# Products of constants on TensorE ahead of eleven events of the last cross attention and ahead of the experts

### What is the reference?

```python
x = _layernorm(x + _L0_attn_ref(x, W_qkv, W_o), axis=-1)            # causal, 16 heads of 8
x = _layernorm(x + _L0_xattn_ref(x, ctx, ctx, Wq, bq, ...), axis=-1)  # 77 context rows
x = _layernorm(x + _L0_ffn_ref(x, Wg, W1, b1, W2, b2), axis=-1)     # top 2 of 8 experts

# in the experts
probs = softmax(xf @ Wg); vals, idx = top_k(probs, 2)
pos = cumsum(one_hot(idx[:, k])) - 1 + counts; keep = pos < 256
h = gelu(xf @ W1[e] + b1[e]); ye = h @ W2[e] + b2[e]; out += combine[:, e] * ye
```

### Which lines change?

A token of TensorE's list may end in a star and a number. Ahead of such an event, once its bank is free, TensorE makes that many products of constants in the event's bank: the 128x128 identity in bf16 by 512 columns of constants. The event that follows overwrites the bank. Eleven events of batches 1, 2 and 3 are marked, with 69 products in all; the five of the last part are XV:3:0:0 with 7, XV:3:1:0 with 2, T:3:x:1 with 3, X2:3 with 10 and C:3 with 17. Ahead of the experts TensorE waits for two counts of a new semaphore, which the two indirect DMAs of the last batch's third send event raise from their issuing engine, and then makes 18 such products in the bank that tokens(0) fills next. Nothing else changes.

```diff
-O:3:s@M P:1:x@0 XM:2:1@M P:3:s@1 XE:2:0:0@2 XE:2:0:1@0 XE:2:0:2@2 XE:2:0:3@0 X2:1@M XV:2:0:0@O L:1@M X1:3@0 XE:2:1:0@1 XV:2:0:1 xq:3@M
-T:2:x:0@0 XE:2:1:1@1 XE:2:1:2@2 XE:2:1:3@0 C:1@M XV:2:1:0@O XV:2:1:1 T:2:x:1@M XU:3:0:0@0 O:2:x@M XU:3:0:1@1 XU:3:0:2@2 XU:3:1:0@0 P:2:x@M
-XU:3:1:1@1 XU:3:1:2@2 XM:3:0@M XE:3:0:0@0 X2:2@M XM:3:1@1 XE:3:0:1@2 XE:3:0:2@0 L:2@M XE:3:0:3@1 XV:3:0:0@O XE:3:1:0@0 XV:3:0:1 XE:3:1:1@1
-XE:3:1:2@0 C:2@M XE:3:1:3@2 T:3:x:0@0 XV:3:1:0@O XV:3:1:1 T:3:x:1@M O:3:x@M P:3:x@M X2:3@M L:3@M C:3@M
+O:3:s@M P:1:x@0 XM:2:1@M P:3:s@1 XE:2:0:0@2 XE:2:0:1@0 XE:2:0:2@2 XE:2:0:3@0 X2:1@M*5 XV:2:0:0@O L:1@M X1:3@0 XE:2:1:0@1 XV:2:0:1 xq:3@M
+T:2:x:0@0 XE:2:1:1@1 XE:2:1:2@2 XE:2:1:3@0 C:1@M*4 XV:2:1:0@O*3 XV:2:1:1 T:2:x:1@M*3 XU:3:0:0@0*2 O:2:x@M XU:3:0:1@1 XU:3:0:2@2 XU:3:1:0@0 P:2:x@M
+XU:3:1:1@1 XU:3:1:2@2 XM:3:0@M XE:3:0:0@0*13 X2:2@M XM:3:1@1 XE:3:0:1@2 XE:3:0:2@0 L:2@M XE:3:0:3@1 XV:3:0:0@O*7 XE:3:1:0@0 XV:3:0:1 XE:3:1:1@1
+XE:3:1:2@0 C:2@M XE:3:1:3@2 T:3:x:0@0 XV:3:1:0@O*2 XV:3:1:1 T:3:x:1@M*3 O:3:x@M P:3:x@M X2:3@M*10 L:3@M C:3@M*17
...
+            def idle(bank, count):
+
+                for _ in range(count):
+                    mm(bank, identb, c_bf[:, 0:4, :].rearrange("p k n -> p (k n)"))
+
             for what in SEQUENCE["PE"]:
                 name, b = what[0], what[1]
+                if what in IDLE:
+                    pe.wait_ge(masks_in, 16)
+                    wait_free(pe, what)
+                    idle(one_bank(what), IDLE[what])
...
             for k in BUFFERS:
                 pe.wait_ge(emptied[k], 1 + max(turn for place, turn in PLACES.values() if place == k))
+
+            pe.wait_ge(few_left, 2)
+            idle(p_d[0][:, 0, :], 18)
             tokens(0)
...
-                                              oob_is_err=False).then_inc(sent, 16)
+                                              oob_is_err=False, engine_sem=few_left if (b, n) == (B - 1, 2) else None).then_inc(sent, 16)
```

More of the change, by code:

```diff
@@ L114 @@
 BUFFERS = "012MO"
+IDLE = {}
 def _parse(text):
@@ L119, in _parse @@
     for token in text.split():
+        token, _, idle = token.partition("*")
         name, _, buffer = token.partition("@")
         name, *args = name.split(":")
-        events.append((tuple([name] + [int(v) if v.isdigit() else v for v in args]), buffer))
+        event = tuple([name] + [int(v) if v.isdigit() else v for v in args])
+        events.append((event, buffer))
+        if idle:
+            IDLE[event] = int(idle)
     return events
@@ L271, in decoder @@
         x2_out = sem("x2_out")
-        sent = sem("sent")
+        sent, few_left = sem("sent"), sem("few_left")
         slots_in = [sem(f"slots_in{k}") for k in range(NG)]
```

### What does the profiler show before the change?

The page is one execution under the profiler, slowest core; times in us unless marked ns, Lnnn a source line. Parts: engine busy times, 40 slices in busy tenths (PEclk is TensorE's granted clock), DMA queues, the critical chain, the costliest instruction groups (busy, mean ns, idle before and its releaser), DMA issues.

```text
span 341.3 us, 7736 instructions
## 1 busy us (share of the span) xinstructions
PE 254.2 (74%) x3034; PEld 149.2 (44%) x3034; DVE 217.2 (64%) x550; ACT 167.0 (49%) x246; POOL 133.1 (39%) x229
## 2 busy tenths in 40 slices
PE   2948799999999999999999676849843006999100
PEld 1515455555555664456444342433222005999100
DVE  0348897797998998986789746784434502443163
ACT  1501557676767777779895535115402001443015
POOL 8074710006650315020445724364253260255433
PEclk9985999999999999999999956575555555999755
DMA  7789460351125402733134342111001004000163
GB/s 177 222 213 202 134 154 23 102 161 54 42 66 145 126 13 76 206 88 98 37 100 143 94 154 61 49 37 44 9 24 31 7 13 127 15 34 38 41 244 123
DMA packets 32019, 31.78 MB, mean 93 GB/s; under 512 B 8537, under 2 KB 26506, under 8 KB 31728
## 3 DMA queue, kind: packets, MB, share of 16 engines
q1 hardware_dynamic: 29584, 27.32, 29.3%
q0 software_dynamic: 1536, 2.44, 2.1%
q10 hardware_dynamic: 864, 1.54, 1.3%
HBM read 15.79 MB, written 7.39 MB: 68 GB/s over the span
## 4 chain that ended last, share of the span: by engine, by line
PE 57%; DVE 11%; issue 9%; POOL 9%; DMA 7%; ACT 4%; SPq 1%; POOLq 0%; ACTq 0%; DVEq 0%
PE p_d L473 25%; PE p_out L473 17%; PE p_m L473 8%; POOL slots_d L1120 4%; DMA w_qkv<-in_w_qkv_t 2%; PE p_m L605 2%; ACT probs L732 2%; DVE pay L996 2%; DMA stack<-parts_k 1%; PE p_m L627 1%; SPq L379 1%; DMA probs_x<-y_d 1%; DVE fin_stats L1026 1%; PE p_d L605 1%; DMA slots_d<-pay,slot 1%
## 5 line engine op out<-in xcount | busy, mean ns | idle before, releaser
L732 ACT ACTIVATE probs<-p_d 128x1024 f32<-128x1024 f32 x80 | 80.3, 1026 | 25.6 <-PE p_d L473 25.3
L473 PE MATMUL p_d<-stack 64*128 64x384 bf16 (+3 forms) x512 | 67.4, 306 | 9.7 <-DVE negmax L938 3.2
L473 PE MATMUL p_d<-c_bf 64*128 64x128 bf16 (+1 forms) x1024 | 55.9, 206 | 0.0
L473 PEld LDWEIGHTS p_d<-c_bf 64*128 64x128 bf16 x1024 | 46.5, 96 | 13.4 <-issue 1.1
L1120 POOL DMA_INDIRECT slots_d<-pay,slot x32 | 31.7, 992 | 40.7 <-DVE slot L906 21.7
L938 DVE TENSOR_REDUCE negmax<-p_d 128x2 f32<-128x1024 f32 x32 | 38.8, 1222 | 11.9 <-PE p_d L473 11.4
L473 PE MATMUL p_out<-probs,v_s 128*32 128x256 f32 (+3 forms) x512 | 44.4, 442 | 0.0
L473 PEld LDWEIGHTS p_d<-stack 64*128 64x128 bf16 x512 | 25.3, 95 | 39.8 <-issue 10.9
L743 ACT ACTIVATE probs_x<-p_d 77x1024 f32<-77x1024 f32 x32 | 31.5, 1019 | 8.1 <-PE p_d L473 7.8
L940 DVE TENSOR_REDUCE negmax<-p_d 128x2 f32<-128x768 f32 x32 | 30.5, 954 | 6.1 <-PE p_d L473 5.5
L784 ACT ACTIVATE probs<-p_d,b 128x256 f32<-128x256 f32 x32 | 13.2, 470 | 37.6 <-PE p_d L473 37.6
(11 more groups left out here) (192 smaller groups left out, 424.9 us busy)
## 6 DMA issues: line engine op xcount, KB each, us to landing
stack<-in_w SPq DMA_DIRECT2D x16, 256.0 KB, 3.4
stack<-parts_q SPq DMA_DIRECT2D x24, 128.0 KB, 2.7
stack<-parts_k SPq DMA_DIRECT2D x24, 128.0 KB, 2.4
stack_xq<-parts_xq SPq DMA_DIRECT2D x24, 128.0 KB, 2.4
slots_d<-in_c_empty SPq DMA_DIRECT2D x4, 260.0 KB, 4.9
probs<-slots_d SPq DMA_DIRECT2D x4, 260.0 KB, 4.0
x_t<-in_x_t SPq DMA_DIRECT2D x4, 256.0 KB, 7.9
x_tok<-in_x SPq DMA_DIRECT2D x4, 256.0 KB, 3.1
```

Source lines behind the costliest of these rows:

```text
L473: return nc.tensor.matmul(dst, lhs, rhs, start=start, stop=stop)
L732: nc.scalar.activation(probs["s"][:, g % 2, u, :], two_banks(("E", b, g, u))[:].rearrange("p e n -> p (e n)"), ACT.Exp, scale=SCALE).then_ ...
```

### What were the times without the change?

| | before |
|---|---|
| device time, median of 3 runs | 345.59 us (343.32 to 347.55) |
| device time of the profiled execution | 343.22 us |
| span of the profile | 341.3 us |
| mean granted clock of TensorE over the span | 0.828 |
| PE busy | 254.2 us (74%), 3034 matmuls |
| DVE, ACT, POOL busy | 217.2, 167.0, 133.1 us |
| chain that ended last | PE 57%, DVE 11%, issue 9%, POOL 9%, DMA 7%, ACT 4% |

### What was expected?

Up to 245 us TensorE's products, mostly at the lower clock from 205 us, set much of the chain, then DVE, GpSimd's sends and DMAs. 2.2 + 3 + 1 - 1, about 5 us, takes 345.6 to 340.3 us, range 335 to 346.

### What happened to the run time?

The edit saved 3.7% of the run time.

The median falls from 346.03 us to 331.71 us (330.63 to 335.02); the ratio is 0.963, with a 95% interval of 0.9569 to 0.9691. The profiled execution took 331.73 us, its span is 329.8 us and its mean granted clock 0.927, against 0.828 before.

The account below looks back on a forecast made before the run.

Parts of the forecast that it names:

- The experts' first products: Start of the experts: eight passes of hidden fall from 3.62 to 1.73 us; with the token products about 2.2 us go.
- The 18 products ahead of them: Ahead of the experts: they need 4 to 8 us, mostly inside the 6.8 us wait, at worst 1.3 us over.
- The last batch's cross attention: 229.6 to 246 us: full clock would halve about 16 us of products; perhaps 4 us gained, 3 counted.
- The fear that the clock falls between added ones: Last cross attention: narrow products ran at 0.50 though TensorE was busy, so the clock may fall again; 3 us counted, not 4.
- Turning, projection and logits behind it: Behind the last cross attention: these give about 1 us.
- The 17 products ahead of C:3: Last count: they fit a 4.3 us wait at full clock (3.7 us), take up to 7.6 at the lower: minus 1.
- The 13 products ahead of the last batch's first exponents (XE:3:0:0): Last cross attention: if the clock stays low they outlast their wait by 2 to 3 us; about 350 us, slower 0.06.

### Why was the prediction wrong: a whole stretch at the lower clock lay ahead of where it began to count?

The main cause of the measured gain is that dense products in TensorE's waits keep it at its full clock through stretches whose own narrow products run at half of it. With the same products and waits but 8 columns in place of 512 the kernel took 346.12 us against 345.0 before (ratio 1.0042, interval 0.9995 to 1.0088), and 331.71 against 346.03 with the full width: nothing else of the change moves the time beyond that interval.

The step that failed: the prediction looked at the trace from 205 us on and, of the cross attention, counted only the products between 229.6 and 246 us of the last batch, 3 us of gain. The clock had fallen at 196.9 us, in a 2.00 us wait for the normalised tokens of batch 1, and TensorE ran at 0.50 up to 210.5 us although it was busy for 12.46 of those 13.60 us. These products (weights by values, logits, projection, turning) lie one behind the other on the chain that ended last, and behind them come the routing of batch 1 and GpSimd's sends. From the turned tokens to the end of that row they take 11.07 us before and 6.01 after. By times counted from the last event ahead of the first added product, the event C:1 (the count of batch 1's chosen experts) comes 5.9 us earlier. With the first five added products alone, 1.25 us of work inside that wait, the kernel took 338.89 us against 345.0, a ratio of 0.9802 (0.9651 to 0.9952), and its trace ends 5.95 us earlier by the same count. This term was missing from the sum, and it was the largest. The change itself pointed there: it marks five events that belong to batches 1 and 2 or open batch 3's cross attention, ahead of the last batch's exponents, and the prediction gave their 17 products neither a gain nor a cost.

The signs were in the profile. The page's line of the granted clock drops to 5 in its 24th slice, which begins at 196.2 us (40 slices of 8.53 us), and up to the experts the slices behind it are 5s, with a 6 and a 7 among them, beside PE digits of up to 9. A slice that is nearly all busy at half the clock is the thing to look for, and the account has to start where the 5s start.

The other terms, against what they measured in the trace, by the starts of events:

- The experts' first products: 2.2 us forecast, 1.9 measured (56.84 us from tokens(0) to the end of the span before, 54.92 after). The 18 products ahead of them ran from 268.35 to 274.04 us and the data came at 274.84 us, so they cost nothing, as forecast.
- The last batch's cross attention, from the turning of batch 2's normalised tokens (X2:2) to the last turning of batch 3's attention (T:3:x:1): 3 us forecast, 3.8 measured (17.08 us before, 13.31 after). The fear that the clock falls between added ones did not come true with all of them in place: it was 1.00 from 224 to 251.2 us. Its reason, that narrow products can run at the lower clock though TensorE is busy, was right: without the 12 products put among them the clock fell at 230 us and stayed at 0.50 to 246 us, and the ratio was 0.973 (0.9667 to 0.9793) beside 0.963 (0.9569 to 0.9691).
- Turning, projection and logits behind it: 1 us forecast, 2.4 measured (1.15 from T:3:x:1 to X2:3, the turning of the last normalised tokens, and 1.28 from there to the routing).
- The 17 products ahead of C:3, the last count: a loss of 1 us was forecast, and about 1 us was lost. They ran for 5.47 us, because the clock fell as they began, where the wait had been 4.28. VectorE had the chosen experts ready at 254.82 us, C:3 began at 256.59, and VectorE waited 1.00 us for it, which it does neither before the change nor in the two runs that kept only products of the first five marked events. The chain after the change runs through them (start, length, what):

```profile
251.29 5.54 PE p_m L481 x19
...
256.85 0.18 DVE tile_base L910
```

- The 13 products ahead of the last batch's first exponents (XE:3:0:0), which the prediction feared could outlast their wait: they took 4.65 us, and that event starts 1.3 us later than in the run that kept only the 17 products of the first five marked events (28.16 against 26.90 us by the same count). The next event, X2:2, starts no more than 0.1 us later (28.50 against 28.38): in that run it waits 0.83 us for the normalised tokens.

The terms that the sum had, 2.2 + 3 + 1 - 1, about 5 us, measured 1.9 + 3.8 + 2.4 - 1.1, or 7.0. What it did not have is the 5.9 us up to C:1, of which 0.4 are lost again up to X2:2, where GpSimd's sends and VectorE's maxima lie on the chain. Together that is 12.5 of the 12.7 us that the two traces differ by from that event on. With the first five products alone the stretch behind C:1 ran at 0.50 from 208.8 to 218.6 us, with all 17 of the first five marked events at 1.00 up to 221 us, and in both X2:2 starts at 28.38 us by the same count: the clock is worth nothing where another engine is waited for.

The Trainium skill, page "TensorE: Matmul & The Clock Gate", Part 1, says that the lower clock is the default state and that activity of TensorE releases it. By that rule the experts' first products had to gain, and the trace agrees (3.62 us for the first eight passes before, 1.99 after). That part of the Trainium skill goes by how busy the engine has been, and here being busy was not enough for 13.6 us: from 196.9 to 210.5 us TensorE is 92% busy (12.46 of 13.60 us) at 0.50. The same page of the Trainium skill, section "HAM oscillation", says that a wait can drop the clock so that the work behind it starts low; the fall at 196.9 us inside a wait shows that, and the fall at 230 us in the run without the 12 products among the last batch's value products, where no wait from 225 us on is longer than 0.5 us, shows that it can fall without a long wait just ahead.

What stays open: with the 12 added products left out that stand ahead of C:1, XV:2:1:0, T:2:x:1 and XU:3:0:0 the kernel took 334.85 us (ratio 0.9694, 0.9632 to 0.9756) against 0.963 (0.9569 to 0.9691) for the whole change, and the intervals overlap. With the first five places empty and all the rest left it took 341.37 us (0.9881, 0.9826 to 0.9936). Whether the early products also help the last batch keep its clock isn't settled by these. Nor is it settled what in the kernel's own products fails to bring the clock back, the part of the array they fill, their columns or their order. That they are fp32 is not enough: in the kernel before, the experts' first fp32 products, 128x128 by 256 columns, began at 0.50 and ran at 1.00 from 289 us on, with no added ones.

### What carries over to other kernels?

Read the granted clock beside the busy share, slice by slice, and begin the account at the first slice where it drops, not at the first mark of the change that looks large: a busy engine at half its clock is time on the path that no wait names. A few dense products inside a short wait can be worth several times their own length (1.25 us of them gave about 6 us here), but only where TensorE sets the pace of what follows. Count them at the lower clock when fitting them into a wait: the 17 ahead of the last count ran past theirs and cost 1 us. Where the kernel's own products are narrow, some dense ones between them can pay too, even in an engine that is not waiting: by the traces 12 of them were worth 2.4 us.

### What did the runs show of the hardware that was not expected?

- TensorE can be busy for a long time without being granted the full clock: 12.46 of 13.60 us at 0.50 in the kernel before (from 196.9 us on), and 12.57 of 16.00 us at 0.50 (from 230 us on) in the run without the 12 products among the last batch's value products.
- Narrow products can keep the full clock for a while, but not reliably: behind the first five added products alone it lasted from 196.3 to 208.7 us (0.99), while in the run without those 12 products it was lost at 230 us in the midst of the same kind of products, 5.16 of the 5.90 us ahead of that being busy.
- The clock can come back too late to be used: in the kernel before it was 0.50 over the 13.6 us of work up to 210.5 us, 1.00 from 211 to 213 us, when TensorE had nothing to do, and 0.50 from 213.9 to 224 us, when it was busy for 8.92 of 10.10 us.
- Constants do as well as data: the added products multiply an identity by constants, and the clock rose while the 18 ahead of the experts ran, from 0.50 up to 271.6 us to 1.00 from 271.7 us on, 3 us ahead of the experts' first data.
